# Loads of the state inputs issued two tiles further ahead of the output stores

### Which function is being tuned?

```python
h = take(W_tok.T, x)                                    # (16, 512, 256)
n = layernorm(h)
u = gelu(n @ W_u.T + b_u) * sigmoid(n @ W_g.T + b_g)
for t in range(512):                                    # state s: (16, 256)
    s = s @ A.T + (u @ Bm.T)[:, t]
    y[:, t] = s @ Cm.T + D
h = h + y
n = layernorm(h)
h = h + (silu(n @ wg.T) * (n @ wu.T)) @ wd.T            # wg, wu: 768 x 256, wd: 256 x 768, integers / 127
```

### What does the change do?

SyncE's program at the end of the kernel is ordered anew. Before, the load of state input i stood between the stores of tiles i-3 and i-2. Now it stands between the stores of tiles i-5 and i-4, with the same waits of its own (`plo_set`, which says that the slot of `s_in` has been read, and `bv_stored`). The other engines' programs, the two slots, the sizes and the number of transfers are as before.

```diff
+BV_AHEAD = 4
@@
             def load_bv(i):
                 sp.wait_ge(bv_stored[i % 2], 16 * (i // 2 + 1))
                 sp.dma_start(s_in[:, i % 2, :], bv_dram[i]).then_inc(bv_loaded[i % 2], 16)

+            def load_next(i):
+
+                sp.wait_ge(plo_set, i - 1)
+                load_bv(i)
+
             def store(j):
                 sp.wait_ge(out_set, 2 * j + 2)
@@
             load_bv(0)
             load_bv(1)
-            for i in range(2, TILES):
-                sp.wait_ge(plo_set, i - 1)
-                load_bv(i)
-                store(i - 2)
-            for j in range(TILES - 2, TILES):
+            for i in range(2, BV_AHEAD):
+                load_next(i)
+            for j in range(TILES):
+                if j + BV_AHEAD < TILES:
+                    load_next(j + BV_AHEAD)
                 store(j)
             sp.wait_ge(stored, 16 * TILES)
```

### What did one profiled run look like?

One profiled execution on the slowest core, in us unless ns is written; L12 is line 12 of the kernel. 1 busy time (PEld: TensorE's weight loads), 2 busy tenths in 40 slices (PEclk: granted clock), 3 DMA queues, 4 the chain that ended last, 5 costly groups with the idle time before them and its releaser, 6 DMA issues.

```text
span 620.9 us, 9499 instructions
## 1 busy us (share of the span) xinstructions
PE 582.9 (94%) x3656; PEld 521.5 (84%) x3656; DVE 411.3 (66%) x859; ACT 248.1 (40%) x429; POOL 164.6 (27%) x200
## 2 busy tenths in 40 slices
PE   5879999999999989599999899999999999999996
PEld 4768888998999988589889889889888988988986
DVE  3776777576765534567677666776776767767764
ACT  2545555454544531043433333442343343333343
POOL 6788776766555200000000000000000000000000
PEclk9999999999999999899999999999999999999999
DMA  5622222112110001000111011011011011011001
GB/s 180 205 84 62 66 60 69 52 60 68 60 52 35 18 18 51 18 1 1 52 52 33 19 52 40 13 51 52 2 52 51 1 53 52 13 38 52 32 3 71
DMA packets 16271, 30.17 MB, mean 49 GB/s; under 512 B 2784, under 2 KB 5472, under 8 KB 16224
## 3 DMA queue, kind: packets, MB, share of 16 engines
q1 hardware_dynamic: 11792, 20.35, 9.6%
q0 software_dynamic: 3072, 8.39, 4.7%
q10 hardware_dynamic: 1360, 0.79, 0.5%
HBM read 16.94 MB, written 12.58 MB: 48 GB/s over the span
## 4 chain that ended last, share of the span: by engine, by line
PE 85%; DVE 6%; DMA 2%; issue 2%; ACT 2%; SPq 0%; POOL 0%; DVEq 0%; ACTq 0%; POOLq 0%
PE up_ps L493 27%; PE st_ps L509 14%; PE up_ps L309 12%; PE st_ps L380 7%; PE xt_ps L331 7%; PE xt_ps L322 5%; PE st_ps L331 3%; PE xt_ps L391 3%; PE st_ps L391 3%; PE st_ps L339 2%; DMA s_in<-bv_dram 2%; DVE xT L768 1%; DVE w_ff L799 1%; PE up_ps L339 1%; DMA raw<-a_n 1%
## 5 line engine op out<-in xcount | busy, mean ns | idle before, releaser
L493 PE MATMUL up_ps<-xT,w_ff 128*128 128x512 f32 x768 | 193.4, 395 | 0.0
L493 PEld LDWEIGHTS up_ps<-xT,w_ff 128*128 128x128 f32 x768 | 137.7, 188 | 25.4
L700 ACT ACTIVATE work<-up_ps 128x512 f32<-128x512 f32 x96 | 57.5, 599 | 167.8 <-PE up_ps L493 167.8
L262 POOL TENSOR_SCALAR var_eps<-mv 128x4 f32<-128x4 f32 x32 | 8.1, 252 | 387.4 <-DVE mv L741 387.3
L917 DVE TENSOR_TENSOR work<-up_ps,work 128x512 f32<-128x512 f32 x96 | 66.1, 689 | 58.0 <-ACT work L700 56.2
L309 PE MATMUL up_ps<-xT,w 128*128 128x512 f32 x384 | 96.8, 401 | 7.8 <-DVE xT L768 7.8
L509 PEld LDWEIGHTS st_ps<-w_ff,hT 128*128 128x128 f32 x768 | 98.6, 188 | 4.1
L509 PE MATMUL st_ps<-w_ff,hT 128*128 128x256 f32 x768 | 100.7, 280 | 0.0
L309 PEld LDWEIGHTS up_ps<-xT,w 128*128 128x128 f32 x384 | 69.9, 188 | 23.8 <-DVE xT L768 7.3
L254 POOL DMA_INDIRECT hres<-table,idx x64 | 67.6, 1056 | 19.1 <-issue 17.3
L910 DVE TENSOR_TENSOR hT<-work,hT 128x512 fp32r<-128x512 f32 x96 | 65.6, 683 | 2.2 <-ACT hT L707 0.6
(11 more groups left out here) (77 smaller groups left out, 579.0 us busy)
## 6 DMA issues: line engine op xcount, KB each, us to landing
out<-hres SPq DMA_DIRECT2D x16, 512.0 KB, 3.0
bv_dram<-bv SPq DMA_DIRECT2D x16, 256.0 KB, 2.0
s_in<-bv_dram SPq DMA_DIRECT2D x16, 256.0 KB, 3.3
hres<-table,idx POOLq DMA_INDIRECT x64, 2.9
hres<-w_gate SPq DMA_DIRECT2D x1, 768.0 KB, 4.8
hres<-w_up SPq DMA_DIRECT2D x1, 768.0 KB, 6.7
hres<-w_down SPq DMA_DIRECT2D x1, 768.0 KB, 9.3
raw<-wu ACTq DMA_DIRECT2D x1, 256.0 KB, 3.1
```

The costliest lines, as they stand in the source:

```text
L493: mm = pe.matmul(up_ps[:, 2 * (m % 2) + side, :], w_gu[:, ws, k, c:c + P], xT[:, rs, k, :], start=n == 0, stop=n == KD * len(parts) - 1)
L700: act.activation(silu[:, m % 2, :], up_ps[:, 2 * (m % 2), :], ACT.Silu, scale=SCALE).then_inc(silu_set, 1)
```

### How fast was the old version?

| | |
|---|---|
| time, median of 3 runs | 623.15 us (622.41 to 624.24) |
| time of the profiled execution | 622.8 us |
| its span in the profile | 620.9 us |
| TensorE (PE) busy | 582.9 us, 94% of the span |
| VectorE (DVE) busy | 411.3 us, 66% |
| ScalarE (ACT) busy | 248.1 us, 40% |
| GpSimd (POOL) busy | 164.6 us, 27% |
| mean granted clock of TensorE | 0.994 of full speed |
| `s_in<-bv_dram` | 16 loads of 256 KB, median 3.3 us from issue to landing |
| `out<-hres` | 16 stores of 512 KB, median 3.0 us |

### Did it help?

The kernel now needs 1.3% less time.

| | before | after |
|---|---|---|
| time, median of 4 executions | 622.78 us (622.08 to 624.24) | 614.73 us (614.0 to 615.4) |
| ratio to before | | 0.9868, 95% interval 0.9844 to 0.9891 |
| profiled execution: time, span | 622.8 us, 620.9 us | 615.3 us, 613.5 us |
| VectorE idle until `s_in` had landed | 32.4 us in 13 waits | none |
| gaps of TensorE in the second phase | 6.0 us in 13 | none |

The kernel is 8 us faster. VectorE's sum now waits for no load. The answer for that line (L894; it was L888) lists what its engine sat idle for before it: of 32.4 us until the load had landed, nothing is left.

What follows compares the result with a forecast made beforehand. The prediction took TensorE to bound the last stage, from 268 us on. Removing 6.0 us of gaps and 2.5 us of longer transposes, together 8.5 us, takes 623.15 to 614.7 us, 8 in 10 between 613.2 and 617.2.

Steps and rivals of the forecast that it cites:

- TensorE sets the time and waits only ahead of the transposes: Last stage, from 268 us: 16 tiles of matmuls follow one another; TensorE stands still 6.0 us in 13 gaps.
- The load was late because it stood behind the store: SyncE's order: load j+3 issued at 430.42, after tile j's store at 429.93; VectorE idle 2.28 us until it landed.
- Normalisation stands behind the sum, and the transposes behind normalisation: VectorE's order in each tile: the late sum, at 433.79, holds up normalisation, which holds up TensorE's eight transposes.
- The transposes have their turn 2 us after normalisation can end: In a tile without VectorE's wait, normalisation ends near 433.6, ahead of the transposes' turn at 435.6; nothing else holds TensorE.
- The sum: Saving over 13 tiles, 293.36 us before: 6.0 us of gaps and 2.5 us of shorter transposes, together 8.5 us.
- The second term: Eight transposes take 1.06 us after a gap and 0.87 without one: 13 x 0.19 = 2.5 us saved.
- The rival, TensorE held to a lower clock once it has no gaps: Three more 15.5 us slices at clock 0.8 cost 9.3 us, ending at 624.0 us; no separate chance given.
- The predicted time: Whole kernel: 614.7 us, from 623.15; chance 0.94 of being faster by over 0.3%.

### Why was the prediction right?

The main cause, shown: SyncE issues its transfers in program order, and before the change each load of a state input stood behind the store of a finished tile. It went out only 1.1 us before VectorE came to the sum that uses it, and took some 3.3 us to land. VectorE idled 32.4 us over 13 tiles, normalisation stood behind it, and TensorE stood still 6.0 us ahead of its transposes. With the loads issued early both numbers are zero, and each of the 13 tiles takes 21.92 us instead of 22.57 on average. These 8.4 us are what took the kernel from 622.78 to 614.73 us.

Point by point:

- *TensorE sets the time and waits only ahead of the transposes, 6.0 us in 13 gaps.* Right: these gaps are gone, no new ones came, and it has no wait from 268 to 605 us. With the loads left out altogether the kernel took 615.04 us, so no more was to be had here.
- *The load was late because it stood behind the store.* Right: an earlier issue is enough. With the load one tile earlier but still right behind a store, and still 3.3 us to landing, VectorE's wait was gone and the kernel took 616.75 us. That the store's traffic had no part is not shown. The load put directly ahead of the store, at the same point of the tile, gave 615.63 us, but it both went out 0.5 us earlier and landed in 2.9 us instead of 3.3. In an ordinary tile the gap was only 0.25 us, so the faster landing alone might have closed it too; no run tries that.
- *Normalisation stands behind the sum, and the transposes behind normalisation.* Right: with the sum and normalisation exchanged on VectorE, and the loads as late as before, ten of the 13 tiles lost their gap and the kernel took 617.06 us. The prediction leaves out that the transposes also wait for the sum itself. It makes no difference while normalisation comes last; with the exchange it is what held the three other tiles.
- *The transposes have their turn 2 us after normalisation can end.* Right, and this decides what a wait costs. Wherever VectorE kept its order, TensorE's gap is VectorE's wait less about 2.03 us: 2.28 gave 0.25 and 3.72 gave 1.68 before the change, 3.21 gave 1.17 with the load ahead of the store, 4.67 gave 2.64 with the load delayed, and 1.50 gave none. Over 13 tiles: 32.4 - 13 x 2.03 = 6.0 us. The 6.0 us are not spread evenly, which the prediction does not say: two tiles, whose loads took 4.78 and 4.56 us to land, have 1.68 and 1.46 us of it, over half. The first row is an ordinary tile before the change, the second the worst one:

```profile
435.87 1.06 PE L322 MATMUL xt_ps<-ident,xn 128*128 128x128 f32 x8 [0.25 <-issue]
...
346.37 1.06 PE L322 MATMUL xt_ps<-ident,xn 128*128 128x128 f32 x8 [1.68 <-issue]
```

- *The sum: 6.0 us of gaps and 13 x 0.19 us of longer transposes, 8.5 us.* Right in size: 13 tiles became 293.36 - 284.96 = 8.4 us shorter (12 of the 13 longer transposes lie between these starts, the last one behind them). The second term matters, but it is not what the prediction calls it. The transposes themselves are hardly shorter: their own rows give 1.06 us behind a gap and 1.03 to 1.04 without one. The chain's 0.87 us is what they add behind the matmuls in front. Without a gap they start 0.17 us before those are shown to end (432.06 for 432.23); behind a gap this overlap is lost too. So a tile with a gap pays the gap and 0.19 us more. The gaps alone would have given 617.2 us.
- *The rival, TensorE held to a lower clock once it has no gaps.* Not seen: the second phase ran all its tiles at one pace, 21.92 us, and at a granted clock of 1.00 in every stretch of about 22 us from 268 to 603 us. The clock fell in the opposite case, when the gaps were made longer.
- *The predicted time, 614.7 us.* Measured 614.73 us. So close a match is partly luck. The forecast took 8.5 us from a median of 623.15 us; with a fourth execution that median is 622.78, and the difference is 8.05. The stretch ahead of the tiles, which the prediction takes as unchanged, was 0.87 us longer in the profiled execution. The medians of kernels whose tiles ran at the same pace were 614.73, 615.04 and 616.75 us.

The Trainium skill, "DMA: Bandwidth & Descriptors", section "Anatomy of one DMA — SWDGE (gpsimd) path", says that DMA engines do not wait on semaphores, and that such a wait happens on the issuing sequencer before dispatch. The trace before, where SyncE is the issuer, agrees: the load followed the store by 430.42 - 429.93 = 0.49 us, although the slot that it fills had been read by 393.61 + 0.68 = 394.29, 36 us earlier. The Trainium skill, "TensorE: Matmul & The Clock Gate", section "Architectural detail: the array is 16× 32×32, not 1× 128×128", says that VectorE's queue is strictly first in, first out while TensorE may pull a weight load ahead of running matmuls. The traces agree with the first: VectorE idled in front of a normalisation that was ready. They agree with the second as well: without a gap the transposes' weight loads began at 431.83, 0.40 us before the matmuls in front ended, and behind a gap at 435.84, 0.22 us after that. How much of the 0.19 us comes from this no run here takes apart.

### What carries over to other kernels?

A transfer that is ready long before it is wanted must not stand, in its issuer's program, behind a wait that comes late; look at what the issuing queue waited for, not only at how long the transfer took. Price such a wait by the slack of the engine that sets the time: here a 32.4 us wait of VectorE was worth 8 us, 20.8 us of it could stay at a cost of some 1.7 us (one tile took 23.3 us and one 22.27, for 21.92), and beyond 2 us a tile the gap grew one for one. A gap can also cost more than its listed length, here 0.19 us more each time. Where the issue order cannot be changed, putting independent work ahead of the waiting instruction can give most of the gain, as it did here.

### What did the runs show of the hardware?

The granted clock fell in the kernel whose loads were delayed by 3 us. TensorE stood still some 2.6 us ahead of the transposes of each tile; eight of the 13 tiles went on at full clock and took 24.6 to 24.8 us, the other five took 26.2 to 26.3 us. Here are windows of 2 us through one of these five (columns: window, its length, TensorE busy with the number of matmuls, granted clock, share of the DMA engines, GB/s):

```profile
399.00:401.00 2.00, 1.46 (x7) 1.00 0.40 131
401.00:403.00 2.00, 0.00 (x0) 1.00 0.00 0
403.00:405.00 2.00, 1.92 (x10) 0.69 0.00 0
405.00:407.00 2.00, 2.00 (x6) 0.50 0.00 0
407.00:409.00 2.00, 2.00 (x16) 0.95 0.00 0
```

After the gap the clock is at 0.50 of full speed, the level of 1.2 GHz, for some microseconds. The next group of eight matmuls took 3.55 us, and 2.10 in the kernel before at full clock:

```profile
404.01 3.55 PE L495 MATMUL up_ps<-xT,w_ff 128*128 128x512 f32 x8
```

The mean of the five is 1.57 us above that of the eight, together 7.9 us. With the 27.6 us of gaps that makes 35.5 us; the 13 tiles became 35.4 us longer (the starts of the transposes of the first and the fourteenth tile are 606.89 - 277.96 = 328.93 us apart, 293.52 in the kernel before by the same view). End to end it was 32.9 us; the kernel before that ran beside it had itself a mean clock of 0.987, against 0.994 in the profile shown first. The Trainium skill, "TensorE: Matmul & The Clock Gate", section "What's actually happening", says that activity releases the throttle and that the half-rate state follows idling; the five tiles agree, while the eight others had the same gap and kept their full clock. Why the same gap lowered the clock in some tiles and not in others no run here settles. The gaps of up to 1.7 us before the change did not lower it: from 268 to 603 us every window of about 22 us had 1.00.

Landing times of a 256 KB load varied with what ran beside it: a median of 3.3 us right behind a 512 KB store, 2.9 us right ahead of one, and 2.6 to 2.7 us some microseconds away from any. Two of the kernel before took 4.78 and 4.56 us, and three with normalisation put first 4.5 to 5.2 us. Why these few are slow was not tried.
